# Layer norm apply split between VectorE and GpSimd, with filler matmuls between the waits of TensorE

## The chip, the cores and the metric

The kernel runs on all 8 cores of one Trainium2 chip. Each core computes 2 of the 16 sequences and no core talks to another. The metric is device microseconds (us) of the slowest core, as the median of several executions.

## The reference

```python
x = x + _layernorm(attn(_layernorm(x)), axis=-1)
x = x + _layernorm(ffn(_layernorm(x)), axis=-1)
# attn: q, k, v = x@Wq, x@Wk, x@Wv in 16 heads of 64; qf = relu(q@Wf+bf), kf = relu(k@Wf+bf)
#       kv = sum over the sequence of kf^T v; out = (qf@kv) / max(qf@sum(kf), 1e-6); out@Wo + bo
# ffn:  h = silu(x@w1*s1) * (x@w2*s2); h = gelu(h@h1*sh1); h = gelu(h@h2*sh2); h@w3*s3
```

x is [16, 2048, 1024] in float32, and the hidden size of the FFN is 4096. The tolerance allows bf16 in the matmuls.

## The kernel before, in words

Everything is feature-major: a tile is 512 tokens (TT), and its 1024 features lie as 8 chunks (NCH) of 128 partitions x 512 tokens. For each of the 2 sequences `emit_seq` does three things. Pass 1 (4 tiles): layer norm of x, K and V, the feature map kf, and the accumulation of kv. Pass 2 (4 tiles): layer norm of x again, Q, the normalizer, the output projection z, a second layer norm (of z, plus x, giving xp) and a third (of xp, giving xn); xp and xn go to HBM. Then `emit_ffn_window` twice (2 tiles each): w1/w2, h1, h2, w3, and for each tile h a last layer norm plus xp, giving the output.

So 40 layer norms run per core: 8 in pass 1, 24 in pass 2, 8 in the FFN. All of them are `ln_fm` (lines 298 to 354). Its steps, with the engine that does each:

- TensorE, lines 311 to 318: 8 matmuls with one output row (`onestat`) over the source and 8 over its squares `sq`, which ScalarE made before.
- VectorE and ScalarE, lines 321 to 334: the mean `msb`, the variance, Ln and Exp for 1/std, and from these the rows `r_bf` and `mr_bf` (1x512).
- TensorE, lines 337 to 340: two matmuls with `onesrow` that broadcast these rows to 128 partitions, in two PSUM banks (`psb` in the trace).
- VectorE, lines 343 to 350, the apply: per chunk a multiply and a subtract, and with `x_add` an add too. That is 16 instructions in a layer norm without `x_add` (24 of the 40) and 24 in one with it (the second of pass 2, and those of the FFN, 16 in all). One input of the multiply and of the subtract is the PSUM bank.

Every engine has its own in-order list of instructions. Order between engines is by counters: `pe`, `ve`, `se` for TensorE, VectorE and ScalarE, and one for each kind of DMA. `p.w(engine, counter, value)` waits. VectorE and ScalarE also wait for their own previous instruction. GpSimd issues DMAs only: the constants, the weights WA and WB, the bf16 copy `xbf` of the tile, and the weight slices `wc` of the FFN (two buffers, 1 MB each). SyncE issues the loads of x (`xb`), the stores of xp, xn and the output, and the loads of xn and xp for the FFN window (`xnw`, `xpr`). The first two weight slices of a window need only that the two buffers are free.

After the layer norm of pass 1 or the first of pass 2, TensorE waits for the whole apply (`ve_xa`) and then runs 8 groups of 8 chunk matmuls, each split in an upper and a lower half (`mm2`, lines 62 and 64). In pass 1 the kv matmuls of every chunk wait until all 8 kf activations are done (`se_kf`).

Of the kernel before, what the change touches and what calls it, by code (L numbers as in the profile page):

```python
# [6 lines left out]
F32 = mybir.dt.float32  # L7
BF16 = mybir.dt.bfloat16
# [17 lines left out]
class P:  # L26
# [110 lines left out]
def build_program(nseq=NSEQ, seq_tiles=SEQ_TILES, win_tiles=WIN_TILES):  # L137
# [27 lines left out]
    B0 = SC + 62 * KB  # L165
# [81 lines left out]
def _barrier(p, engines="TVSY", dma=()):  # L247
    cur = {k: p.c[k] for k in ("pe", "ve", "se")}
    own = {"T": "pe", "V": "ve", "S": "se"}
    for e in engines:  # L250
        for sem, v in cur.items():
            if own.get(e) != sem:
                p.w(e, sem, v)
        for dsem in dma:
            p.w(e, dsem, p.c[dsem])


def emit_all(p, dr, nseq, seq_tiles, win_tiles):
# [12 lines left out]
        "l3_ve": 0,  # L271
        "ltmp_ve": 0,
# [27 lines left out]

def ln_fm(p, st, bank_wait, bank_consumed, src_f32, src_bf, dst, stat_banks,
          x_add=None, src_ve=0):
# [5 lines left out]
    bank_wait(bs)  # L308
    p.w("T", "se", se_sq)
# [25 lines left out]
    ve_r = p.c["ve"]  # L335
    p.w("T", "ve", ve_r)
# [15 lines left out]
    bank_consumed(bm)  # L352
    bank_consumed(bs)
    return {"pe_stats": pe_stats, "pe_bc": pe_bc, "ve_end": p.c["ve"]}


def emit_seq(p, dr, st, s, seq_tiles, win_tiles, bank_wait, bank_consumed, out_dmas):
# [52 lines left out]
    for tile in range(seq_tiles):  # L410
# [17 lines left out]
        p.w("T", "dwA", st["wA_val"])  # L428
        p.w("T", "ve", ve_xa)
        kql = [t["kq"][:, oc * TT:(oc + 1) * TT] for oc in range(NCH)]  # L430
        for oc in range(NCH):
# [10 lines left out]
            p.w("S", "ve", st["l3_ve"])  # L442
            p.act(t["ltmp3"][:, :], ps[bA][:, :], AF.Identity)
# [11 lines left out]
        for sub in range(4):  # L455
            pairs = ((0, 1), (2, 3)) if sub % 2 == 0 else ((4, 5), (6, 7))
            for vh in range(2):
# [11 lines left out]
                p.w("S", "ve", st["l3_ve"])  # L469
                p.act(t["ltmp3"][:, :], ps[bA][:, :], AF.Identity)  # L470
# [8 lines left out]

        for c in range(NCH):  # L480
# [32 lines left out]
        st["xbuf_free"][b] = [("ve", p.c["ve"]), ("se", p.c["se"])]  # L513
# [23 lines left out]
    for tile in range(seq_tiles):  # L537
# [18 lines left out]
        p.w("T", "dwA", st["wA_val"])  # L556
        p.w("T", "ve", ve_xa)
        kql = [t["kq"][:, oc * TT:(oc + 1) * TT] for oc in range(NCH)]
        for oc in range(NCH):
# [10 lines left out]
            p.w("S", "ve", st["l3_ve"])  # L570
            p.act(t["ltmp3"][:, :], ps[bA][:, :], AF.Identity)
# [61 lines left out]
        p.w("S", "pe", st["sq_last_pe"])  # L633
        for oc in range(NCH):
# [10 lines left out]
            p.w("S", "ve", st["l3_ve"])  # L645
            p.act(t["ltmp3"][:, :], ps[bA][:, :], AF.Identity,
# [59 lines left out]
def emit_ffn_window(p, dr, st, s, w, seq_tiles, win_tiles, bank_wait, bank_consumed,  # L706
# [141 lines left out]
    for h in range(NH):  # L848
        fbf = [fl(ic, h) for ic in range(NCH)]
        p.w("S", "pe", st["sq_last_pe"])  # L850
        p.w("S", "ve", st["ltmp_ve"])
        for ic in range(NCH):
            p.act(t["sq"][:, ic * TT:(ic + 1) * TT], fbf[ic], AF.Square)
        xprl = [t["xpr"][:, h * 4096 + ic * TT: h * 4096 + (ic + 1) * TT]
# [14 lines left out]
def _prep_inputs(L0_attn_x, L0_attn_Wq, L0_attn_Wk, L0_attn_Wv, L0_attn_Wo,  # L869
# [43 lines left out]
    sh["bfrow"] = asc(np.concatenate([bfv, bfv])[None, :].astype(f32))  # L913
    sh["onestat"] = np.full((128, 1), 1.0 / D, f32)
# [31 lines left out]
```

How the kernel before makes its waits and increments, by code:

```python
    def _inc(self, ins, sem, n):  # L40
        if sem is None:
            return
        self.bump(sem, n)
        if ins is not None:
            ins.then_inc(self.S[sem], n)
# [1 line left out]
    def w(self, eng, sem, val):  # L47
        if val <= 0:
            return
        if self.E == eng:
            self.h.wait_ge(self.S[sem], val)
# [16 lines left out]
    def act(self, out, in_, func, bias=0.0, scale=1.0, sem="se"):  # L68
        ins = None
        if self.E == "S":
            if self.c["se"] > 0:
                self.h.wait_ge(self.S["se"], self.c["se"])
            ins = self.h.activation(out, in_, func, bias=bias, scale=scale)
        self._inc(ins, sem, 1)
# [1 line left out]
    def _vsync(self):  # L76
        if self.E == "V" and self.c["ve"] > 0:
            self.h.wait_ge(self.S["ve"], self.c["ve"])
```

## Time and profile before

| | us |
|---|---|
| median of 3 executions | 8279.21 (8267.47 to 8731.4) |
| profiled execution, its own time | 8260.96 |
| profiled execution, span of the slowest core | 8259.2 |
| spans of the 8 cores | 8236.2 to 8259.2 |
| busy on that core: PE / DVE / ACT / POOL | 6060.0 / 2196.1 / 1759.4 / 214.4 |

The profile names TensorE PE (its weight loads PEld), VectorE DVE, ScalarE ACT, GpSimd POOL and SyncE SP. The line of a row is often that of a helper, so the names of the tiles tell which step it is. The busy share of PE is an average over stages that are limited in different ways. In the timeline a row is start, duration, engine, line, operation, and in brackets the idle time before it and what ended that.

### The profile page before, as it was taken

How to read it: one execution, taken by the hardware profiler on the slowest of the kernel's cores; microseconds unless marked ns; L12 is line 12 of the kernel's file. 1: busy time of each engine (PE TensorE's matmuls, PEld its weight loads, DVE VectorE, ACT ScalarE, POOL GpSimd, SP SyncE). 2: the span in 40 equal slices, each digit the busy share in tenths (PEclk: the TensorE clock that was granted, in tenths of full speed). 3: DMA queues.
4: the chain of work that ended last, by engine and by line, in shares of the span. 5: the costliest groups of instructions: out<-in, count | busy, mean ns of one | idle time of the engine just before them, and what ended most of it. 6: DMA issues, size and time to landing. Idle time of an engine off the chain costs nothing.

```text
span 8259.2 us, 123751 instructions; the slowest of 8 cores (8236.2 to 8259.2 us)
## 1 busy us (share of the span) xinstructions
PE 6060.0 (73%) x50896; PEld 2916.0 (35%) x50896; DVE 2196.1 (27%) x3064; ACT 1759.4 (21%) x2717; POOL 214.4 (3%) x393
## 2 busy tenths in 40 slices
PE   4633336799996679999746333467999966799996
PEld 2211112355553334455322111123445522355553
DVE  2355543200002330000233555432000123200002
ACT  1222213211111321111112221232111113211111
POOL 0000000000000000000000000000000000000000
PEclk8666668999998889999866666689999988899998
DMA  3311012243443224444333110123434422244443
GB/s 67 62 36 41 16 36 42 57 77 73 77 91 79 42 52 77 78 77 77 72 77 66 32 41 16 36 42 62 77 73 78 98 67 46 52 77 77 77 77 77
DMA packets 106521, 511.40 MB, mean 62 GB/s; under 512 B 7600, under 2 KB 24048, under 8 KB 56816
## 3 DMA queue, kind: packets, MB, share of 16 engines
q0 software_dynamic: 76400, 402.82, 26.7%
q1 hardware_dynamic: 29568, 100.67, 3.4%
q8 instruction: 413, 6.77, 0.3%
q14 instruction: 140, 1.15, 0.1%
HBM read 864.23 MB, written 41.94 MB: 110 GB/s over the span
## 4 chain that ended last, share of the span: by engine, by line
PE 60%; DVE 19%; ACT 9%; DMA 7%; issue 4%; DVEq 1%; ACTq 0%; POOL 0%; SPq 0%; POOLq 0%
PE psb L62 51%; DVE ltmp L84 7%; ACT ltmp L73 5%; DMA wc<-w_t 4%; PE psb L64 4%; PE psb L56 4%; DVE normsb L112 3%; ACT sq L73 2%; DVE xa L84 2%; DVE a L98 2%; DMA xbf<-x 1%; ACT vsb L73 1%; DVE y L84 1%; DVE xp L84 1%; DVE outt L84 1%
## 5 line engine op out<-in xcount | busy, mean ns | idle before, releaser
L62 PE MATMUL psb<-a,wc 64*128 64x512 bf16 x10240 | 2225.8, 378 | 50.1 <-DVE a L98 27.1
L64 PE MATMUL psb<-a,wc 64*128 64x512 bf16 x10240 | 2226.0, 378 | 0.0
L84 DVE TENSOR_TENSOR ltmp<-ltmp,psb 128x512 f32<-128x512 f32 x1152 | 791.6, 687 | 4245.4 <-ACT ltmp L73 4227.1
L62 PE MATMUL psb<-b,wc 64*128 64x512 bf16 x8192 | 1775.5, 377 | 12.0 <-ACT b L73 12.0
L64 PE MATMUL psb<-b,wc 64*128 64x512 bf16 x8192 | 1775.5, 377 | 0.0
L73 ACT ACTIVATE ltmp<-psb 128x512 f32<-128x512 f32 x1216 | 726.2, 597 | 3833.1 <-PE psb L64 3380.6
L62 PE MATMUL psb<-xnw,wc 64*128 64x512 bf16 x4096 | 984.8, 393 | 620.5 <-DMA wc<-w_t 393.3
L62 PEld LDWEIGHTS psb<-a,wc 64*128 64x128 bf16 x10240 | 965.5, 94 | 1149.1 <-issue 71.8
L62 PEld LDWEIGHTS psb<-b,wc 64*128 64x128 bf16 x8192 | 771.5, 94 | 855.2 <-issue 21.5
L64 PE MATMUL psb<-xnw,wc 64*128 64x512 bf16 x4096 | 988.0, 395 | 0.0
L64 PEld LDWEIGHTS psb<-a,wc 64*128 64x128 bf16 x10240 | 965.3, 94 | 0.0
L62 PEld LDWEIGHTS psb<-xnw,wc 64*128 64x128 bf16 x4096 | 383.8, 97 | 1161.2 <-issue 814.3
L64 PEld LDWEIGHTS psb<-b,wc 64*128 64x128 bf16 x8192 | 771.4, 94 | 0.0
L62 PE MATMUL psb<-xa,WA 64*128 64x512 bf16 x1024 | 262.8, 412 | 214.6 <-DVE xa L84 210.0
L64 PEld LDWEIGHTS psb<-xnw,wc 64*128 64x128 bf16 x4096 | 380.8, 98 | 0.0
L64 PE MATMUL psb<-xa,WA 64*128 64x512 bf16 x1024 | 263.6, 414 | 0.0
L56 PE MATMUL psb<-z,onestat 128*1 128x512 bf16 x128 | 55.5, 612 | 279.3 <-ACT sq L73 279.3
L56 PE MATMUL psb<-r_bf,onesrow 1*128 1x512 bf16 x40 | 23.2, 580 | 304.1 <-DVE mr_bf L105 304.1
L73 ACT ACTIVATE a<-ltmp,sh 128x512 bf16<-128x512 f32 x256 | 184.8, 722 | 260.1 <-DVE ltmp L84 260.1
L73 ACT ACTIVATE b<-ltmp,sh 128x512 bf16<-128x512 f32 x256 | 184.8, 722 | 257.2 <-DVE ltmp L84 257.2
L73 ACT ACTIVATE ltmp<-ltmp,s 128x512 f32<-128x512 f32 x256 | 184.7, 722 | 256.7 <-DVE ltmp L84 256.6
L62 PEld LDWEIGHTS psb<-xa,WA 64*128 64x128 bf16 x1024 | 97.4, 101 | 369.6 <-issue 300.7
(95 smaller groups left out, 3594.1 us busy)
## 6 DMA issues: line engine op xcount, KB each, us to landing
wc<-h_t POOLq DMA_DIRECT2D x256, 1024.0 KB, 8.8
wc<-w_t POOLq DMA_DIRECT2D x96, 1024.0 KB, 9.0
xb<-x SPq DMA_DIRECT2D x16, 2048.0 KB, 9.7
xbf<-x POOLq DMA_DIRECT2D x16, 1024.0 KB, 9.4
xp_hbm<-xp SPq DMA_DIRECT2D x8, 2048.0 KB, 10.0
xpr<-xp_hbm SPq DMA_DIRECT2D x8, 2048.0 KB, 15.2
out<-outt SPq DMA_DIRECT2D x8, 2048.0 KB, 6.9
xn_hbm<-xa SPq DMA_DIRECT2D x8, 1024.0 KB, 4.0
```

The source lines that it names most:

```text
L56: ins = self.h.matmul(out, lhsT, rhs, start=start, stop=stop)
L62: self.h.matmul(outA, lhsT[0:64, :], rhs[0:64, :], start=start, stop=stop, tile_position=(0, 0))
L64: ins = self.h.matmul(outB, lhsT[64:128, :], rhs[64:128, :], start=start, stop=stop, tile_position=(64, 0))
L73: ins = self.h.activation(out, in_, func, bias=bias, scale=scale)
L84: ins = self.h.tensor_tensor(out, in0, in1, op)
L98: ins = self.h.scalar_tensor_tensor(out, in0, scal, in1, op0, op1)
L112: ins = self.h.reciprocal(out, in_)
```

## The change

In `ln_fm` the two broadcast banks are first copied to SBUF as bf16 (`lrbc`, `lmrbc`) by VectorE, and the banks are free from there. The apply of the even chunks stays on VectorE and that of the odd chunks goes to GpSimd (`gtt`, counter `gp`), with scratch tiles of its own (`ltmp3`, `vsb2`). Whoever waited for the apply now waits for both counters. The barriers know `gp` too.

`weave` puts filler matmuls on TensorE (`mmwarm`: one output row, 512 columns, on a constant tile `warm512`, result unused): 3 after each of the 8 squares, 4 after each of three steps of the statistics, and, ahead of the K or Q matmuls, 4 after each of the 8 chunks of the apply. That is 24 + 12 in each layer norm and 32 more in 16 of them.

In pass 1 the kv matmuls of chunk c wait for the kf activation of chunk c alone.

```diff
+    def gtt(self, out, in0, in1, op, sem="gp"):
+        ins = None
+        if self.E == "G":
+            if self.c["gp"] > 0:
+                self.h.wait_ge(self.S["gp"], self.c["gp"])
+            ins = self.h.tensor_tensor(out, in0, in1, op)
+        self._inc(ins, sem, 1)
...
+def weave(p, bank_wait, wb, checkpoints, per=3):
+    t = p.t
+    bank_wait(wb)
+    for sem, v in checkpoints:
+        p.w("T", sem, v)
+        for _ in range(per):
+            p.mmwarm(t["ps"][wb][0:1, :], t["onestat"][:, 0:1], t["warm512"][:, :])
...
+    if warm_bank is not None and sq_ck:
+        weave(p, bank_wait, warm_bank, sq_ck, per=3)
     p.w("T", "se", se_sq)
...
+    if warm_bank is not None:
+        ck = [("ve", ve_v), ("se", p.c["se"]), ("ve", ve_r)]
+        weave(p, bank_wait, warm_bank, ck, per=4)
     p.w("T", "ve", ve_r)
...
     p.w("V", "pe", pe_bc)
+    p.vcopy(t["lrbc"][:, :], ps[bm][:, :])
+    p.vcopy(t["lmrbc"][:, :], ps[bs][:, :])
+    bank_consumed(bm)
+    bank_consumed(bs)
+    ve_bcs = p.c["ve"]
+    p.w("G", "ve", ve_bcs)
+    apply_ck = []
     for ic in range(NCH):
         srcm = src_f32[ic] if src_f32 is not None else src_bf[ic]
-        p.tt(t["ltmp"][:, :], srcm, ps[bm][:, :], ALU.mult)
-        if x_add is None:
-            p.tt(dst[ic], t["ltmp"][:, :], ps[bs][:, :], ALU.subtract)
+        if ic % 2 == 0:
+            p.tt(t["ltmp"][:, :], srcm, t["lrbc"][:, :], ALU.mult)
+            if x_add is None:
+                p.tt(dst[ic], t["ltmp"][:, :], t["lmrbc"][:, :], ALU.subtract)
+            else:
+                p.tt(t["ltmp2"][:, :], t["ltmp"][:, :], t["lmrbc"][:, :], ALU.subtract)
+                p.tt(dst[ic], t["ltmp2"][:, :], x_add[ic], ALU.add)
+            apply_ck.append(("ve", p.c["ve"]))
         else:
-            p.tt(t["ltmp2"][:, :], t["ltmp"][:, :], ps[bs][:, :], ALU.subtract)
-            p.tt(dst[ic], t["ltmp2"][:, :], x_add[ic], ALU.add)
+            p.gtt(t["ltmp3"][:, :], srcm, t["lrbc"][:, :], ALU.mult)
+            if x_add is None:
+                p.gtt(dst[ic], t["ltmp3"][:, :], t["lmrbc"][:, :], ALU.subtract)
+            else:
+                p.gtt(t["vsb2"][:, :], t["ltmp3"][:, :], t["lmrbc"][:, :], ALU.subtract)
+                p.gtt(dst[ic], t["vsb2"][:, :], x_add[ic], ALU.add)
+            apply_ck.append(("gp", p.c["gp"]))
...
         p.w("T", "dwA", st["wA_val"])
+        weave(p, bank_wait, 0, sn1["apply_ck"], per=4)
         p.w("T", "ve", ve_xa)
+        p.w("T", "gp", sn1["gp_end"])
...
-            p.w("T", "se", se_kf)
+            p.w("T", "se", kf_se[c])
```

What stands on the engines, at three places.

VectorE, the apply of the first layer norm of pass 1, before (`xb_68` is the tile of x, `xa` the normed tile, `psb` the banks):

```order
L105 CAST mr_bf<-msb 1x512 [waits ve]
L84 TENSOR_TENSOR ltmp<-xb_68,psb 128x512 [waits pe,ve]
L84 TENSOR_TENSOR xa<-ltmp,psb 128x512 [waits ve]
L84 TENSOR_TENSOR ltmp<-xb_68,psb 128x512 [waits ve]
L84 TENSOR_TENSOR xa<-ltmp,psb 128x512 [waits ve]
```

and now, with the same steps (line numbers are those of the changed kernel):

```order
L120 CAST mr_bf<-msb 1x512 [waits ve]
L120 CAST lrbc<-psb 128x512 [waits pe,ve]
L120 CAST lmrbc<-psb 128x512 [waits ve]
L99 TENSOR_TENSOR ltmp<-xb_72,lrbc 128x512 [waits ve]
L99 TENSOR_TENSOR xa<-ltmp,lmrbc 128x512 [waits ve]
```

Two copies came in, the pair stands 4 times instead of 8, and its second input is in SBUF.

GpSimd, the end of the last tile of pass 2 and the start of the FFN window, before (`xbf` is the bf16 copy of x, `wc` a weight slice):

```order
L125 DMA WA<-wq 128x8x1024 [waits pe]
L125 DMA WB<-wo 128x8x1024
L125 DMA xbf<-x 128x8x512 [waits pe] x3
L125 DMA wc_66<-w_t 128x4096
L125 DMA wc_67<-w_t 128x4096
L125 DMA wc_66<-w_t 128x4096 [waits pe]
```

and now:

```order
L64 TENSOR_TENSOR xp<-vsb_61,xb_73 128x512 [waits gp]
L64 TENSOR_TENSOR ltmp_59<-xp,lrbc 128x512 [waits ve,gp]
L64 TENSOR_TENSOR xa<-ltmp_59,lmrbc 128x512 [waits gp]
L140 DMA wc_70<-w_t 128x4096
L140 DMA wc_71<-w_t 128x4096
L140 DMA wc_70<-w_t 128x4096 [waits pe]
```

(between the third and the fourth row the pair for `xa` stands three times more). The first two slices of the window were issued right after the last `xbf`; now they stand behind every apply of pass 2, and likewise behind both layer norms of a window.

TensorE, the first layer norm, before:

```order
L56 MATMUL psb<-xbf,onestat 1x512 [waits dcon,dbf,se]
L56 MATMUL psb<-xbf,onestat 1x512 x7
L56 MATMUL psb<-sq,onestat 1x512 x8
L56 MATMUL psb<-r_bf,onesrow 128x512 [waits ve]
L56 MATMUL psb<-mr_bf,onesrow 128x512
L62 MATMUL psb<-xa,WA 128x512 [waits dwA,ve]
```

and now, from the statistics on:

```order
L56 MATMUL psb<-sq,onestat 1x512 x8
L72 MATMUL psb<-warm_55,onestat 1x512 [waits ve]
L72 MATMUL psb<-warm_55,onestat 1x512 x3
L72 MATMUL psb<-warm_55,onestat 1x512 [waits se]
L72 MATMUL psb<-warm_55,onestat 1x512 x3
L72 MATMUL psb<-warm_55,onestat 1x512 [waits ve]
L72 MATMUL psb<-warm_55,onestat 1x512 x3
L56 MATMUL psb<-r_bf,onesrow 128x512 [waits ve]
```

The last four filler matmuls wait for `mr_bf`, the same step that the broadcast waits for, and stand ahead of it.

## Rows read from the trace of the kernel before

**Rows 1.** The page: granted clock in 40 slices.
```profile
PEclk8666668999998889999866666689999988899998
```

**Rows 2.** Waits of PE: waited for, us in total, times, longest.
```profile
PE psb L56 <- DVE mr_bf L105: 304.1, 40, 15.8
PE psb L62 <- DVE xa L84: 210.0, 16, 13.5
PE psb L62 <- DMA xnw<-xn_hbm: 117.5, 4, 32.7
```

**Rows 3.** Timeline, pass 1, second tile: statistics, apply, first K matmul.
```profile
139.11 0.72 DVE L84 TENSOR_TENSOR kv<-kv,psb 128x129 f32<-128x129 f32 x2 [0.58 <-PE psb L56]
140.18 3.57 PE L56 MATMUL psb<-xbf,onestat 128*1 128x512 bf16 x8 [0.81 <-ACT sq L73]
146.73 0.68 DVE L105 COPY msb<-psb 1x512 f32<-1x512 f32 x1 [6.89 <-PE psb L56]
...
152.50 0.58 PE L56 MATMUL psb<-r_bf,onesrow 1*128 1x512 bf16 x1 [5.95 <-DVE mr_bf L105]
153.68 0.69 DVE L84 TENSOR_TENSOR ltmp<-xb,psb 128x512 f32<-128x512 f32 x1 [1.33 <-PE psb L56]
166.61 0.58 PE L62 MATMUL psb<-xa,WA 64*128 64x512 bf16 x1 [13.10 <-DVE xa L84]
```

**Rows 4.** Timeline, pass 2: apply of the second layer norm, then the third.
```profile
720.59 0.69 DVE L84 TENSOR_TENSOR ltmp<-z,psb 128x512 f32<-128x512 bf16 x1 [1.32 <-PE psb L56]
739.18 0.69 DVE L84 TENSOR_TENSOR xp<-ltmp,xb 128x512 f32<-128x512 f32 x1
751.67 3.57 PE L56 MATMUL psb<-z,onestat 128*1 128x512 bf16 x8 [31.26 <-ACT sq L73]
781.81 0.68 DVE L105 COPY msb<-psb 1x512 f32<-1x512 f32 x1 [4.32 <-DMA xn_hbm<-xa]
```

**Rows 5.** Groups by form: busy us, mean ns of one, idle before.
```profile
L84 DVE TENSOR_TENSOR outt<-ltmp,xpr 128x512 f32<-128x512 f32 x64 | 44.3, 692 | 6.7
L105 DVE CAST rbc<-psb 128x512 bf16<-128x512 f32 x64 | 44.2, 691 | 7.3 <-PE psb L56 0.9
L112 DVE RECIPROCAL normsb<-normsb 2x512 f32<-2x512 f32 x64 | 213.8, 3341 | 7.0 <-DVE normsb L91 0.5
```

**Rows 6.** Windows of pass 1: length, PE, PEld, DVE, ACT, POOL busy, granted clock, DMA.
```profile
124.00:126.00 2.00, 2.00 (x10) 0.93 (x10) 0.00 (x0) 0.60 (x1) 0.00 (x0) 0.50 0.00 0
144.00:146.00 2.00, 2.00 (x7) 0.65 (x6) 0.00 (x0) 0.00 (x0) 0.00 (x0) 0.55 1.02 289
146.00:148.00 2.00, 0.55 (x3) 0.04 (x1) 1.17 (x2) 0.00 (x0) 0.00 (x0) 1.00 1.03 389
```

**Rows 7.** Timeline, pass 2: Q matmuls at the low and at the high clock.
```profile
607.57 0.63 PE L62 MATMUL psb<-xa,WA 64*128 64x512 bf16 x1
608.00 0.63 PE L62 MATMUL psb<-xa,WA 64*128 64x512 bf16 x1
...
610.07 0.38 PE L62 MATMUL psb<-xa,WA 64*128 64x512 bf16 x1
...
610.29 0.38 PE L62 MATMUL psb<-xa,WA 64*128 64x512 bf16 x1
```

**Rows 8.** Windows of the FFN: a window's start, then the second weight pair.
```profile
2662.00:2664.00 2.00, 0.00 (x0) 0.00 (x0) 0.00 (x0) 0.00 (x0) 0.00 (x0) 0.50 1.05 366
2712.00:2714.00 2.00, 0.00 (x0) 0.00 (x0) 0.27 (x2) 1.32 (x2) 0.00 (x0) 0.50 1.10 229
```

**Rows 9.** Timeline: DMA issue and first matmul, at a window's start and at the second weight pair.
```profile
2658.55 1.68 SPq L125 DMA_DIRECT2D xnw<-xn_hbm  x2
2671.17 0.58 PE L62 MATMUL psb<-xnw,wc 64*128 64x512 bf16 x1 [32.70 <-DMA xnw<-xn_hbm]
...
2707.42 1.06 POOL L125 DMA_DIRECT2D wc<-w_t  x2 [127.70 <-PE psb L64]
2720.95 0.58 PE L62 MATMUL psb<-xnw,wc 64*128 64x512 bf16 x1 [14.07 <-DMA wc<-w_t]
```

More of the change, by code:

```diff
@@ L57, in mm, with gw, mmwarm @@
         self._inc(ins, sem, 1)
+    def gtt(self, out, in0, in1, op, sem="gp"):
[5 more added lines that the diff above has]
+        self._inc(ins, sem, 1)
+    def gw(self, sem, val):
+        self.w("G", sem, val)
+    def mmwarm(self, out, lhsT, rhs):
+        if self.E == "T":
+            self.h.matmul(out, lhsT, rhs, start=True, stop=True)
     def mm2(self, outA, outB, lhsT, rhs, start, stop, sem=None):
@@ L164, in build_program @@
     SC = 3584
-    B0 = SC + 62 * KB
+    B0 = SC + 64 * KB
     lay = [
@@ L182, in build_program @@
         ("ltmp3", [128, TT], F32, SC + 36 * KB),
+        ("lrbc", [128, TT], BF16, SC + 34 * KB),
+        ("vsb2", [128, TT], F32, SC + 62 * KB),
+        ("lmrbc", [128, TT], BF16, SC + 35 * KB),
         ("msb", [1, TT], F32, SC + 4 * KB),
@@ L247, in _barrier @@
 def _barrier(p, engines="TVSY", dma=()):
-    cur = {k: p.c[k] for k in ("pe", "ve", "se")}
-    own = {"T": "pe", "V": "ve", "S": "se"}
+    cur = {k: p.c[k] for k in ("pe", "ve", "se", "gp")}
+    own = {"T": "pe", "V": "ve", "S": "se", "G": "gp"}
     for e in engines:
@@ L271, in emit_all @@
         "l3_ve": 0,
+        "l3_gp": 0,
         "ltmp_ve": 0,
@@ L298, in emit_all @@
     p.w("Y", "dout", p.c["dout"])
+def weave(p, bank_wait, wb, checkpoints, per=3):
[5 more added lines that the diff above has]
+            p.mmwarm(t["ps"][wb][0:1, :], t["onestat"][:, 0:1], t["warm512"][:, :])
 def ln_fm(p, st, bank_wait, bank_consumed, src_f32, src_bf, dst, stat_banks,
-          x_add=None, src_ve=0):
+          x_add=None, src_ve=0, sq_ck=None, warm_bank=None):
     t = p.t
@@ L478, in emit_seq @@
                 bank_consumed(bB)
+        kf_se = [0] * NCH
         for c in range(NCH):
@@ L556, in emit_seq @@
         p.w("T", "dwA", st["wA_val"])
+        weave(p, bank_wait, 0, sn1["apply_ck"], per=4)
         p.w("T", "ve", ve_xa)
+        p.w("T", "gp", sn1["gp_end"])
         kql = [t["kq"][:, oc * TT:(oc + 1) * TT] for oc in range(NCH)]
@@ L633, in emit_seq @@
         p.w("S", "pe", st["sq_last_pe"])
+        zsq_ck = []
         for oc in range(NCH):
@@ L656, in emit_seq @@
             p.act(t["sq"][:, oc * TT:(oc + 1) * TT], zl[oc], AF.Square)
+            zsq_ck.append(("se", p.c["se"]))
         p.w("V", "dsp", p.c["dsp"])
         xpl = [t["xp"][:, ic * TT:(ic + 1) * TT] for ic in range(NCH)]
-        sn2 = ln_fm(p, st, bank_wait, bank_consumed, None, zl, xpl, (4, 5), x_add=xf, src_ve=p.c["ve"])
+        sn2 = ln_fm(p, st, bank_wait, bank_consumed, None, zl, xpl, (4, 5), x_add=xf,
+                    src_ve=p.c["ve"], sq_ck=zsq_ck, warm_bank=0)
         ve_xp = p.c["ve"]
-        st["xbuf_free"][b] = [("ve", ve_xp), ("se", p.c["se"])]
+        gp_xp = sn2["gp_end"]
+        st["xbuf_free"][b] = [("ve", ve_xp), ("se", p.c["se"]), ("gp", gp_xp)]
         load_entry(j + 2)
         p.w("Y", "ve", ve_xp)
+        p.w("Y", "gp", gp_xp)
         p.dma("Y", dr["xp_hbm"][s, tile], t["xp"][:, :], "dsp")
         p.w("S", "ve", ve_xp)
+        p.w("S", "gp", gp_xp)
         p.w("S", "pe", sn2["pe_stats"])
+        sq3_ck = []
         for ic in range(NCH):
@@ L857, in emit_ffn_window @@
         p.w("V", "dout", p.c["dout"])
-        ln_fm(p, st, bank_wait, bank_consumed, None, fbf, outl, (0, 1), x_add=xprl, src_ve=p.c["ve"])
+        ln_fm(p, st, bank_wait, bank_consumed, None, fbf, outl, (0, 1), x_add=xprl,
+              src_ve=p.c["ve"], sq_ck=sq4_ck, warm_bank=4)
         ve_out = p.c["ve"]
         p.w("Y", "ve", ve_out)
+        p.w("Y", "gp", p.c["gp"])
         tglob = w * win_tiles + h
```

39 lines of the change are left out of this document (29 added, 10 removed).

## The prediction

> **What bounds the kernel now.** Read the page first: the clock granted to TensorE is about 0.9 and more in the long FFN stretches and 0.6 in passes 1 and 2, two stretches of five or six slices [rows 1]. So the FFN runs near full speed, and the layer norms lie where TensorE mostly waits. The waits say for what [rows 2]: 210.0 us in 16 waits of some 13 us for `xa`, the applies ahead of K and Q; 304.1 us in 40 waits for `mr_bf`, the serial chain of small steps between statistics and broadcast, with whatever VectorE still had to finish ahead of it; 117.5 us in 4 waits for the window's `xnw`. The timeline then gives one layer norm as a serial chain [rows 3]: statistics from 140.18, first small step 146.73, broadcast 152.50, first multiply 153.68, first K matmul 166.61. The pitch of the apply is 0.79 us per instruction (153.68 to 166.61 holds 16 of them and 0.3 us of handover), so 12.67 us; the apply with `x_add` has 24, from 720.59 to 739.87, 19.0 us plus one late start [rows 4]. In every layer norm the next thing waits for the last chunk of it: K or Q, the squares on ScalarE, the store of xn, the output. VectorE's time here is therefore time of the kernel, and a faster apply would show in full.
>
> **The apply.** Removed from VectorE: 8 of 16, or 12 of 24 instructions. Added to it: two copies out of PSUM, nearest row 0.691 us each [rows 5], 0.79 with the gap, so 1.58. The kept instructions now have both inputs in SBUF; the row with that property (`outt`) is 0.692, the same as with PSUM [rows 5], so they get no cheaper: 8 x 0.79 = 6.3 us or 12 x 0.79 = 9.5. GpSimd gets as many. Its path decides, as it starts with VectorE, and whoever waits, waits for both. No row shows a tensor instruction on GpSimd. From below I bound its pitch p by VectorE's 0.79; from above by the dearest instruction on 512 elements, the reciprocal, 3.34 [rows 5]. GpSimd's own duration I put at 1.2, near the first end, since a multiply is not a reciprocal. But I do not expect the two engines to run side by side: both now read two operands from SBUF in each instruction, where VectorE read one, and I take them to alternate. One pair then costs 0.69 + 1.2 = 1.9 us, each engine's handover lying under the other's turn. So p = 1.9. An apply of 16 takes 1.58 + 8 x 1.9 = 16.8 us (+4.1), one of 24 takes 1.58 + 12 x 1.9 = 24.4 (+5.4). 24 x 4.1 + 16 x 5.4 = 185 us slower. That they alternate rests on no row.
>
> The Trainium skill has the rule for this: "SBUF — State Buffer", section "Who interferes with whom", says that a VectorE instruction with two SBUF inputs contends with a GpSimd instruction that reads SBUF, and that the loser waits for the whole instruction. No row here shows it, since GpSimd only issued DMAs. "GPSIMD Engine Reference", section "Performance versus the Vector engine", gives 4497 ns against 2293 for 2048 elements, a ratio of 1.96; an estimate by it is 692 x 1.96 = 1.36 us, with which the pair would be 2.05 and the whole kernel some 58 us slower than my sum.
>
> **The filler matmuls.** One costs 0.43 us at the low clock (granted 0.50, 1.2 GHz) and 0.22 at the high one (1.00, 2.4 GHz), by the steps between starts in [rows 7].
> (1) In the statistics chain the last 4 stand between `mr_bf` and the broadcast, on the path 40 times: 0.9 to 1.7 us. I take 1.3, less 0.2 for a broadcast that is sometimes at the higher clock: 40 x 1.1 = 44.
> (2) Ahead of K and Q the last 4 follow the last chunk: 1.3. They can spare the cold start, 7 steps from 607.19 to 610.07 at 0.43 instead of 0.22, 1.5 us [rows 7]; I count half of it. 16 x (1.3 - 0.75) = 9.
> (3) The 24 ahead of the statistics. In pass 1 the squares are done when kv ends, and 16 statistics matmuls take until 146.6 [rows 3]. The rows say that one-row matmuls do raise the clock, but only after 5 us: 0.55 in the window from 144, 1.00 from 146, after a start at 140.18 [rows 3, 6]. From 139.4 on: 12 matmuls at 0.43, 12 at 0.22, then 16 at 0.22 end at 150.6, 4.0 us later; the earlier kv start gives 0.9 back, 3 x 8 = +25. In the second layer norm of pass 2 TensorE comes hot from z and its fillers lie under the last square, so the statistics are cheaper: I take 1.2 us, 8 times, -10. The third and those of the FFN are hidden under squares (statistics started at 751.67 only because of ScalarE [rows 4]): -10 together. In the first layer norm of pass 2 they lie under the apply before and the store of xn, for which VectorE waits another 4.32 us [rows 4]: 0.
> Sum 44 + 9 + 25 - 20 = +58. The bounds: all at the high clock, (1) 0.4 x 40, (2) -0.6 x 16, (3) about -36, so -30; all at the low clock, 1.7 x 56 + 5 x 8 and 1.3 x 16 elsewhere, about +155.
>
> A rule speaks against me here. "TensorE: Matmul & The Clock Gate", section "HAM oscillation — how this bites in real kernels", wants idle gaps of the engine kept short so that the clock stays high, which is what the fillers do. Yet in pass 1 the row from 124 to 126 shows PE busy for 2.00 of 2.00 us with the small kf matmuls at a clock of 0.50 [rows 6], so being busy alone did not raise it. By the rule this term would be -30, by that row nearer +155; my sum stands between.
>
> **The weights of a window.** GpSimd's list is in order, and the first two slices of each window now stand behind its last apply. Before, they were long there and only `xnw` was awaited: 2658.55 to 2671.17, 12.6 us with the DMA engines full [rows 8, 9]. A pair of slices alone takes 13.5 us from issue to matmul, again with the DMA engines full [rows 8, 9], some 10.6 us of it at all sixteen, as I read the windows between 2709 and 2720. Both now start together: 10.6 us later at the second window, and some 6 at the first, where the store of xn leaves room at first. 2 x 10 + 2 x 6 = +32. Bounds: 0, if the two overlap after all, and 4 x 13.5 = 54. The loads of `xbf` are issued some 17 us later than before, and are needed only a tile later (80 us in pass 1): nothing.
>
> **Sum.** 185 + 58 + 32 = 275 on an own time of 8260.96, whose span is 8259.2: 8536. The median of the runs is 18 us above that execution, so 8550 (rounded from 8554). In terms of p: change = 24(1.58 + 8p - 12.67) + 16(1.58 + 12p - 19.0) + 90 = 384p - 455. It is nothing at p = 1.19, +2% at 1.62, -2% at 0.76.
>
> **Rivals.**
> (A) The engines run side by side, at GpSimd's own pace of 1.2 plus its handover, p = 1.3 (or up to 1.6). For it: VectorE's rows do not differ with the place of the input. Against: nothing in the trace tests it. 384 x 1.3 - 455 = +44, so 8323.
> (B) Faster: side by side, GpSimd as quick as VectorE (p = 0.79), and the fillers keep the clock up (-30 instead of +58). Place: the 40 applies and the start of each matmul group. 384 x 0.79 - 455 - 88 = -240, so 8039. It decides from p = 1.19 downwards, or 1.42 with the clock term. For it: every microsecond of the apply is exposed. Against: it needs the lower bound itself and the best clock at once.
> (C) GpSimd is slow, or is slowed beyond turns (duration 2.2, pair 2.9): 384 x 2.9 - 455 = +659, so 8938. For it: the upper bound lies even above; against: it is far from the rows of such multiplies.
> (D) The change does not split anything: had GpSimd to wait for VectorE's chunks, p would be 1.6 at once. The order shows only its own counter and the two copies, so I give it nothing of its own.
>
> **How the numbers follow.** About 2% is what a measurement of this kernel tells from no change, 165 us. The forecast (p from 1.62 to 2.4) has 0.51; C 0.14; A 0.27, of which nearly all lies within 2%, and mild forms of B 0.02 more; B in full 0.06. Slower 0.65, same 0.29, faster 0.06. The range runs from p = 1.22 (8290) to p = 2.67 (8850); its lower end takes in A. It leaves out B and C.
>
> **What would show it.** The GpSimd rows `ltmp<-xb,lrbc` from start to start: 1.9 us means alternation, with VectorE's rows of the apply no longer at a steady 0.79; 1.3 with VectorE done at half time means A. The wait of PE for `xa` would be about 17 us a time in place of 13. The wait for `wc` at a window's start would be new, 4 times. The granted clock in pass 1 would move above 0.6 if the fillers work, and the statistics after them run at a 0.22 step. The prediction is wrong if GpSimd's pitch is below 1.6, if VectorE keeps 0.79 beside it, or if passes 1 and 2 run at a clock near 1.

## The result and the profile after

| | before | changed |
|---|---|---|
| median of 10 executions each, side by side on one chip, us | 8275.95 (8261.91 to 8763.25) | 8913.03 (8450.95 to 9387.46) |
| ratio of their times | | 1.0224, 95% interval 1.0204 to 1.0243 |

The two medians can't be divided: in most executions of the changed kernel, its profiled one among them (cores 0 to 3), one die ran at a lower granted clock, which the ratio and every time below leave out. The three executions left of the ten took 8451 to 8462 us. So the kernel became 2.2% slower, some 185 us, where 8536 to 8550 was forecast from 8261. All rows below are of cores 4 to 7, and where nothing else is said, of core 4, which is compared with core 4 of before (span 8236.2 us, clock 0.857).

Spans and granted clock, changed kernel, cores 4 to 7:

```profile
core 4: 8390.2 us, clock 0.880
core 5: 8406.4 us, clock 0.879
core 6: 8430.2 us, clock 0.875
core 7: 8418.5 us, clock 0.875
```

The clock rose and the span rose with it. Core 4 lost 154 us. The timeline of the second tile of pass 1 shows most of how, against [rows 3] (first the end of the statistics and the broadcast; columns as there):

```profile
144.10 7.14 PE L72 MATMUL psb<-warm,onestat 128*1 128x512 bf16 x24
151.08 1.89 PE L56 MATMUL psb<-xbf,onestat 128*1 128x512 bf16 x8
152.81 1.89 PE L56 MATMUL psb<-sq,onestat 128*1 128x512 bf16 x8
154.87 0.68 DVE L120 COPY msb<-psb 1x512 f32<-1x512 f32 x1 [10.27 <-PE psb L56]
...
158.76 3.29 PE L72 MATMUL psb<-warm,onestat 128*1 128x512 bf16 x8 [0.34 <-ACT vsb L88]
160.08 0.41 DVE L120 CAST mr_bf<-msb 1x512 bf16<-1x512 f32 x1
161.97 0.39 PE L56 MATMUL psb<-r_bf,onesrow 1*128 1x512 bf16 x1
```

Before, 8 statistics matmuls took 3.57 us [rows 3], now 1.89: they run at the high clock. But the 24 fillers ahead of them take 7.14 us. And from the start of `mr_bf` to the first work on the broadcast banks (162.75 below) it is 2.67 us where it was 1.74: the last four fillers lie between.

Then the apply, VectorE and GpSimd:

```profile
162.75 0.69 DVE L120 CAST lrbc<-psb 128x512 bf16<-128x512 f32 x1 [2.25 <-PE psb L56]
163.54 0.69 DVE L120 CAST lmrbc<-psb 128x512 bf16<-128x512 f32 x1
164.34 0.69 DVE L99 TENSOR_TENSOR ltmp<-xb,lrbc 128x512 f32<-128x512 f32 x1
164.46 1.59 POOL L64 TENSOR_TENSOR ltmp<-xb,lrbc 128x512 f32<-128x512 f32 x1 [71.85 <-DVE lmrbc L120]
165.14 1.45 DVE L99 TENSOR_TENSOR xa<-ltmp,lmrbc 128x512 bf16<-128x512 f32 x1
166.19 1.42 POOL L64 TENSOR_TENSOR xa<-ltmp,lmrbc 128x512 bf16<-128x512 f32 x1
166.70 1.46 DVE L99 TENSOR_TENSOR ltmp<-xb,lrbc 128x512 f32<-128x512 f32 x1
167.75 1.41 POOL L64 TENSOR_TENSOR ltmp<-xb,lrbc 128x512 f32<-128x512 f32 x1
168.25 1.45 DVE L99 TENSOR_TENSOR xa<-ltmp,lmrbc 128x512 bf16<-128x512 f32 x1
...
175.89 1.16 POOL L64 TENSOR_TENSOR xa<-ltmp,lmrbc 128x512 bf16<-128x512 f32 x1 [0.49 <-POOL ltmp L64]
178.15 0.39 PE L77 MATMUL psb<-xa,WA 64*128 64x512 bf16 x1
```

Read the durations, not only the starts. VectorE's first multiply takes 0.69, as it started before GpSimd had anything to do; from the second on each takes 1.45. GpSimd's first takes 1.59, the later ones 1.41 to 1.42, and the last, alone, 1.16. Both advance by 1.56 per instruction (165.14, 166.70, 168.25 and 166.19, 167.75). That reads as taking turns: an engine at its own pace would not change its duration when the other stops. From 162.75 to 177.05 (175.89 and its 1.16) the apply takes 14.3 us, where core 4 took 12.6 before.

The waits of PE (waited for, us in total, times, longest), against [rows 2]:

```profile
PE psb L77 <- DMA wc<-w_t: 394.4, 28, 15.2
PE psb L77 <- DMA xnw<-xn_hbm: 171.4, 4, 48.4
PE psb L72 <- DVE vsb L113: 161.8, 40, 12.6
PE psb L72 <- DVE xa L99: 87.3, 43, 4.5
```

Before, `mr_bf` was awaited for 301.5 us and `xa` for 210.1 on this core. Now only 2.9 us are left for `mr_bf` and 87.3 for `xa`, because the fillers wait in place of the broadcast and of the K and Q matmuls (the rows with L72), step by step, and their own time counts as busy. A busy PE is therefore no sign of progress here. The wait for `xnw` grew from 116.6 on this core to 171.4, and the timeline at the second window's start shows why, against [rows 9]:

```profile
2698.24 1.26 POOL L64 TENSOR_TENSOR outt<-vsb,xpr 128x512 f32<-128x512 f32 x1 [0.45 <-POOL vsb L64]
2699.45 1.13 POOL L140 DMA_DIRECT2D wc<-w_t  x2
2700.16 2.02 SPq L140 DMA_DIRECT2D xnw<-xn_hbm  x2
2726.86 0.58 PE L77 MATMUL psb<-xnw,wc 64*128 64x512 bf16 x1 [48.43 <-DMA xnw<-xn_hbm]
```

The weight slices are issued right behind the last apply instruction of GpSimd, together with `xnw`, and it is 26.7 us to the first matmul where it was 12.6. The wait is put down to `xnw`, but what was issued later than before is `wc`. Both go through the same DMA engines, whose busy share is 0.93 to 1.07 in each 5 us from 2700 to 2720.

The 154 us of core 4, term by term, from the timelines of all 40 layer norms and 4 windows (the applies as medians, the step after `mr_bf` as a mean):

| term | forecast | measured |
|---|---|---|
| apply without `x_add`, 24 times: 12.57 to 14.2 us | +98 | +39 |
| apply with `x_add`, 16 times: 18.93 to 20.85 | +86 | +31 |
| `mr_bf` to the first use of the broadcast, 40 times: 1.74 to 2.68 | +44 | +38 |
| first step of the last layer norm to VectorE's second product of w1 and w2, 4 windows: 179.9 to 237.3 in sum, less the terms above | +32 | +47 |
| everything else (fillers elsewhere, the higher clock, weights of later slabs), as what is left | +14 | -1 |
| sum (forecast rounded as there) | +275 | +154 |

Core 4 was the fastest core of the profiled execution. In four other executions the slowest core stands 48 to 67 us above the fastest (before: 23.0 in the profiled one). That wider spread is the rest of the 185 us, and the part that was not forecast at all.

### The profile page after: what moved, and what is told of

It reads as the page before. It is cut to its first block, busy times and chain, and to the rows that moved or that the text cites. A ratio compares the mean times of both kernels' runs of the same rounds, so it can differ in the third digit from the quotient of the medians.

```text
span 8931.1 us, 128759 instructions; the slowest of 8 cores (8390.2 to 8931.1 us)
## 1 busy us (share of the span) xinstructions
PE 7108.3 (80%) x52840; PEld 3220.2 (36%) x52848; DVE 2257.4 (25%) x2760; ACT 1758.9 (20%) x2717; POOL 771.4 (9%) x778
## 3 DMA queue, kind: packets, MB, share of 16 engines
q14 instruction: 144, 1.18, 0.0%
## 4 chain that ended last, share of the span: by engine, by line
PE 69%; DVE 11%; DMA 7%; ACT 5%; POOL 3%; issue 3%; another core or an unknown queue 1%; DVEq 0%; ACTq 0%; POOLq 0%; SPq 0%
PE psb L77 57%; PE psb L79 4%; DMA wc<-w_t 4%; PE psb L72 4%; PE psb L56 3%; DVE ltmp L99 3%; ACT ltmp L88 3%; DVE normsb L127 2%; POOL ltmp L64 1%; DVE xa L99 1%; DMA xnw<-xn_hbm 1%; ACT sq L88 1%; DVE a L113 1%; POOL vsb L64 1%
## 5 line engine op out<-in xcount | busy, mean ns | idle before, releaser
L77 PE MATMUL psb<-a,wc 64*128 64x512 bf16 x10240 | 2461.4, 406 | 50.4 <-DMA wc<-h_t 37.0
L79 PE MATMUL psb<-a,wc 64*128 64x512 bf16 x10240 | 2461.5, 406 | 0.0
L77 PE MATMUL psb<-b,wc 64*128 64x512 bf16 x8192 | 1966.1, 405 | 12.0 <-ACT b L88 12.0
L79 PE MATMUL psb<-b,wc 64*128 64x512 bf16 x8192 | 1966.2, 405 | 0.0
L99 DVE TENSOR_TENSOR ltmp<-ltmp,psb 128x512 f32<-128x512 f32 x1024 | 704.6, 688 | 4697.5 <-ACT ltmp L88 4671.2
L77 PE MATMUL psb<-xnw,wc 64*128 64x512 bf16 x4096 | 1055.9, 419 | 640.1 <-DMA wc<-w_t 405.8
L77 PEld LDWEIGHTS psb<-a,wc 64*128 64x128 bf16 x10240 | 1024.3, 100 | 1308.1 <-issue 69.5
L77 PEld LDWEIGHTS psb<-b,wc 64*128 64x128 bf16 x8192 | 819.3, 100 | 1005.5 <-issue 22.1
L72 PE MATMUL psb<-warm,onestat 128*1 128x512 bf16 x1952 | 624.4, 477 | 697.0 <-ACT sq L88 294.1
L79 PE MATMUL psb<-xnw,wc 64*128 64x512 bf16 x4096 | 1057.8, 420 | 0.0
L79 PEld LDWEIGHTS psb<-a,wc 64*128 64x128 bf16 x10240 | 1024.2, 100 | 0.0
L77 PEld LDWEIGHTS psb<-xnw,wc 64*128 64x128 bf16 x4096 | 410.4, 102 | 1219.8 <-issue 802.6
L79 PEld LDWEIGHTS psb<-b,wc 64*128 64x128 bf16 x8192 | 818.9, 100 | 0.0
L72 PEld LDWEIGHTS psb<-warm,onestat 128*1 128x1 bf16 x1952 | 173.0, 95 | 1142.3 <-issue 1088.9
L140 POOL DMA_DIRECT2D wc<-h_t x256 | 135.3, 529 | 3920.1 <-PE psb L79 3885.1
L79 PEld LDWEIGHTS psb<-xnw,wc 64*128 64x128 bf16 x4096 | 408.8, 103 | 0.0
```

Source lines behind the costliest of these rows:

```text
L72: self.h.matmul(out, lhsT, rhs, start=True, stop=True)
L77: self.h.matmul(outA, lhsT[0:64, :], rhs[0:64, :], start=start, stop=stop, tile_position=(0, 0))
L79: ins = self.h.matmul(outB, lhsT[64:128, :], rhs[64:128, :], start=start, stop=stop, tile_position=(64, 0))
L99: ins = self.h.tensor_tensor(out, in0, in1, op)
L140: ins = self.h.dma_start(out=out, in_=in_)
```

## The experiments

The theory on hand after the result: the two engines take turns when both read two operands from SBUF (some 70 us), the fillers cost some 64 us, and the late weight slices some 47. The rivals were that GpSimd's instruction takes 1.56 us by itself, and that fillers or weights cost nothing and the loss lies elsewhere. The time given for a kernel is its lowest, 8450.95 for the changed one; before had 8258 to 8262 as its lowest beside all of them. Single kernels move by 10 to 20 us through the waits for the later weight slices (`wc<-w_t` 383 to 421 us in total over all of these kernels, and not in step with any edit), so differences below that are read from the rows alone.

**No filler matmuls at all.**

```diff
 def weave(p, bank_wait, wb, checkpoints, per=3):
+    return
     t = p.t
```

> The changed kernel (about 8455 us) without any filler matmul and without their waits. Theory 1 (the fillers cost more than the clock gives): in the trace of the changed kernel the last step of the statistics chain to the first work of the apply went from 1.74 to some 2.6 us in each of 40 layer norms (36 us), and the pass 1 tiles carry some 3.5 us more each that the apply does not explain (28 us): without fillers 8390 us, broadcast step back at 1.74. Rival (the fillers pay for themselves, since the K, Q and statistics matmuls start at the high clock): 8455 us or more.

8405.32, against 8450.95: 46 us less. The step from `mr_bf` to the broadcast is back at 1.74, the applies stay at 14.2 and 20.85, and the windows too (PE's wait for `xnw` 173.7). So applies and windows owe nothing to the fillers. The number needs care: on the slowest core it is 46 us, but core 4 in this profile spans 8399.2 against 8390.2, with 20 us more waiting for later weight slices (414.8). The gain lies mostly in the spread between cores, 8384 to 8404 now. Passes 1 and 2 by themselves (from the start to the first w1 matmul, and from the last output of the first sequence to the next such matmul) take 2443 and 2447 us on cores 4 and 5 of the changed kernel, and 2425 to 2432 on cores 4 to 7 of this one. So where the spread plays no part, the fillers cost some 16 us in the passes: the matmuls that they speed up give back much of the 38.

**Fillers alone**, with the apply of before (the kernel before plus `weave` and the kf wait).

```diff
-        if ic % 2 == 0:
-            p.tt(t["ltmp"][:, :], srcm, t["lrbc"][:, :], ALU.mult)
...
+        p.tt(t["ltmp"][:, :], srcm, ps[bm][:, :], ALU.mult)
+        if x_add is None:
+            p.tt(dst[ic], t["ltmp"][:, :], ps[bs][:, :], ALU.subtract)
```

> The changed kernel with the apply of before: all chunks on VectorE, reading PSUM, no copies, nothing on GpSimd but DMAs. Fillers and the earlier kv start stay. Theory 1: the split and the weights queued behind it cost some 70 + 50 us, so 8335 us. Rival (the fillers are nearly all of the loss): 8430 us or more.

Ratio 1.0055 (1.0014 to 1.0095), 8287.8 at the lowest against 8261.08: the fillers cost some 27 us by the lowest times and 45 by the ratio, with no split anywhere. That is 47 less than the 8335 expected: without the split the wide spread between cores is gone too (8269 to 8292). Passes 1 and 2 take 2362 us in the mean of the 8 cores, 15 more than before (2347). The kf wait, which is in this kernel too, changes nothing that could be measured by itself (below). The page of this kernel shows that the fillers do what they are for, the granted clock in passes 1 and 2 up from 0.6 to 0.7 or 0.8 [rows 1], 0.888 in the mean:

```profile
PEclk9877768999998889999878777789999988899998
```

and in its list of spans:

```profile
core 4: 8281.1 us, clock 0.888
```

Clock is gained and time lost. It is the cleanest test of the argument for the fillers, and it speaks against them.

**VectorE reads the broadcast from PSUM again**, GpSimd from its copies. The two banks are therefore free only after the apply, as before; all else is as in the changed kernel.

```diff
-            p.tt(t["ltmp"][:, :], srcm, t["lrbc"][:, :], ALU.mult)
+            p.tt(t["ltmp"][:, :], srcm, ps[bm][:, :], ALU.mult)
...
-                p.tt(dst[ic], t["ltmp"][:, :], t["lmrbc"][:, :], ALU.subtract)
+                p.tt(dst[ic], t["ltmp"][:, :], ps[bs][:, :], ALU.subtract)
```

> The changed kernel, but the even chunks on VectorE read the broadcast rows in PSUM again (one SBUF operand in multiply and subtract); GpSimd reads the SBUF copies as in the changed kernel. Same number of instructions on each engine. Theory 1 (the two engines take turns because both read two operands in SBUF): VectorE's pitch in the apply falls from 1.56 to 0.79, GpSimd's to its own pace of 1.15 to 1.3, total about 8335 us. Rival (GpSimd's own pace is 1.56 whatever VectorE reads): VectorE at 0.79, GpSimd still at 1.56, total 8455 us.

8357.99, 93 us less and 23 above what was expected, from a single execution whose cores lie between 8283.5 and 8356.4. The rows decide it. Its timeline, same tile:

```profile
161.25 0.69 DVE L99 TENSOR_TENSOR ltmp<-xb,psb 128x512 f32<-128x512 f32 x1
161.37 1.15 POOL L64 TENSOR_TENSOR ltmp<-xb,lrbc 128x512 f32<-128x512 f32 x1 [70.97 <-DVE lmrbc L120]
162.04 0.69 DVE L99 TENSOR_TENSOR xa<-ltmp,psb 128x512 bf16<-128x512 f32 x1
162.65 1.16 POOL L64 TENSOR_TENSOR xa<-ltmp,lmrbc 128x512 bf16<-128x512 f32 x1
163.96 1.15 POOL L64 TENSOR_TENSOR ltmp<-xb,lrbc 128x512 f32<-128x512 f32 x1
...
166.79 0.69 DVE L99 TENSOR_TENSOR xa<-ltmp,psb 128x512 bf16<-128x512 f32 x1
```

VectorE is at 0.69 with a step of 0.79 and done at half time; GpSimd is at 1.15 with a step of 1.30. One operand moved from SBUF to PSUM undoes the contention of the multiplies and subtracts. The add of `x_add` still has both operands in SBUF on both engines, and there it comes back, in the groups of the same kernel (count | busy, mean ns):

```profile
L64 POOL TENSOR_TENSOR xa<-ltmp,lmrbc 128x512 bf16<-128x512 f32 x96 | 110.9, 1155 | 14.7 <-POOL ltmp L64 1.4
L99 DVE TENSOR_TENSOR outt<-ltmp,xpr 128x512 f32<-128x512 f32 x32 | 42.1, 1317 | 3.3
L64 POOL TENSOR_TENSOR outt<-vsb,xpr 128x512 f32<-128x512 f32 x32 | 44.6, 1394 | 4.9 <-POOL vsb L64 0.4
```

**All chunks on GpSimd.**

```diff
-        if ic % 2 == 0:
+        if ic < 0:
             p.tt(t["ltmp"][:, :], srcm, t["lrbc"][:, :], ALU.mult)
```

> The changed kernel with all 8 chunks of the apply on GpSimd, VectorE idle there: GpSimd's own pitch by itself. Theory 1 (1.56 us is a pair of turns): pitch 1.15 to 1.25, so applies of 20.8 and 30.4 us, about 8765 us. Rival (1.56 is GpSimd's own pitch): applies of 26.5 and 39 us, about 9040 us.

8851.78, spans 8801 to 8850. With VectorE idle, GpSimd's own pace is exact:

```profile
175.58 1.15 POOL L64 TENSOR_TENSOR xa<-ltmp,lmrbc 128x512 bf16<-128x512 f32 x1
176.88 1.15 POOL L64 TENSOR_TENSOR ltmp<-xb,lrbc 128x512 f32<-128x512 f32 x1
```

1.30 from start to start, not the 1.15 to 1.25 expected, and that is the miss of 87 us: twice as many instructions, each with the 0.15 between one and the next. The rival, 1.56 on its own, falls. The add of `x_add` takes GpSimd 1.26 by itself (1262 ns in the mean, both operands f32), against 1.52 in the changed kernel.

**The first weight pair of a window issued ahead of the last applies.**

```diff
+        if tile == seq_tiles - 1:
+            ffn_slice_dma(p, st, dr, "w1_t", 0)
+            ffn_slice_dma(p, st, dr, "w2_t", 0)
         p.w("V", "dsp", p.c["dsp"])
...
+    if (w + 1) * win_tiles < seq_tiles:
+        ffn_slice_dma(p, st, dr, "w1_t", 0)
+        ffn_slice_dma(p, st, dr, "w2_t", 0)
     p.w("V", "dxr", dxr_val)
```

> The changed kernel (about 8455 us) with the first pair of weight slices of each FFN window issued ahead of the applies on GpSimd, as it stood before. In the trace the time from the last layer norm's first step to the first w1 result grew from 42, 48, 41, 48 us to 55, 65, 52, 65, of which the apply and the broadcast explain some 2.5 each: 47 us. Theory 1 (the slices come late and share the DMA engines with xnw): 8408 us, and the four waits for xnw back to about 117 us in sum. Rival (xnw itself is late for another reason, since SyncE now waits for GpSimd too): 8455 us.

8411.89, 39 us less. Its wait for `xnw`:

```profile
PE psb L77 <- DMA xnw<-xn_hbm: 126.9, 4, 35.1
```

44.5 us less than in the changed kernel, about the window term of 47. From the first step of the last layer norm to the second product of w1 and w2 it is 45.3, 52.4, 45.0 and 51.1 us in the four windows, from 55.4, 65.0, 52.0 and 64.9. Core 4 of this profile ran at a mean clock of 0.832, so its span says nothing; these rows are mostly waits for DMAs. The fastest core of the 8411.89 execution spans 8342.8, and 8390.2 is the least of any core of the changed kernel: 47 us less.

**Without the four fillers between `mr_bf` and the broadcast.**

```diff
-        ck = [("ve", ve_v), ("se", p.c["se"]), ("ve", ve_r)]
+        ck = [("ve", ve_v), ("se", p.c["se"])]
```

> The changed kernel without the 4 filler matmuls between mr_bf and the broadcast, the other fillers kept. Theory 1 (they stand on the path 40 times at 0.9 us): 8419 us, the step from mr_bf to the apply back from 2.6 to 1.5 to 1.74 us. Rival (the matmuls before them are late anyway, so PE only works off the earlier eight): the step stays above 2 us, and the total at 8445 us or more.

8400.33, 51 us less, more than the 32 expected; the step is back at 1.65 us in the mean (1.3 to 2.1), from 2.68, which explains 41. The rest is within what a single kernel moves by. Core 4 alone is only 17 us shorter (8373.6), but in this execution it has stretches at a granted clock of 0.81 that it does not have in the profile of the changed kernel (see the spread between cores, below).

**Only the 24 fillers ahead of each statistics.**

```diff
-    if warm_bank is not None:
+    if False:
         ck = [("ve", ve_v), ("se", p.c["se"]), ("ve", ve_r)]
...
-        weave(p, bank_wait, 0, sn1["apply_ck"], per=4)
```

> The changed kernel with only the 24 fillers ahead of the statistics; the 12 in the statistics chain and the 32 ahead of K or Q are gone. Theory 1 (these 24 cost in pass 1 what they give elsewhere, the loss is in the others): 8405 us, as without any filler (e1). Rival (they are the loss, being the most on the path of pass 1): 8440 us or more.

8422.21, between the two expectations, 17 above the kernel without any. With 421.2 us its waits for later slices were the longest of all, so the sign of this part stays open; no gain is shown.

**The kf wait by chunk, alone, in the kernel before.**

```diff
-            p.w("T", "se", se_kf)
+            p.w("T", "se", kf_se[c])
```

> The kernel before with nothing but the kv matmuls' wait by chunk. Theory 1: the 0.9 us that PE waits for the last kf activation goes, 8 times: 8263 us against 8270, the same within noise. Rival (kv is then held by its PSUM banks and by VectorE, and nothing is gained): 8270 us.

8257.41 against 8258.38: nothing that can be measured, though 7 was expected; with one such execution, 7 us could hide.

**A version that uses what was found.** No fillers; TensorE broadcasts twice, once into the two banks that VectorE reads at once, and once into two others, which ScalarE copies to `lrbc` and `lmrbc`; GpSimd gets 2 of 8 chunks, 3 with `x_add`; the first weight pair early.

```diff
+    cm, cs = (4, 5) if bm == 0 else (0, 1)
+    p.mm(ps[cm][:, :], t["onesrow"][:, :], t["r_bf"][:, :], start=True, stop=True, sem="pe")
+    p.mm(ps[cs][:, :], t["onesrow"][:, :], t["mr_bf"][:, :], start=True, stop=True, sem="pe")
+    p.act(t["lrbc"][:, :], ps[cm][:, :], AF.Identity)
+    p.act(t["lmrbc"][:, :], ps[cs][:, :], AF.Identity)
+    gset = (1, 4) if x_add is None else (1, 4, 6)
...
-        if ic % 2 == 0:
-            p.tt(t["ltmp"][:, :], srcm, t["lrbc"][:, :], ALU.mult)
+        if ic not in gset:
+            p.tt(t["ltmp"][:, :], srcm, ps[bm][:, :], ALU.mult)
```

> A version made from what the first runs showed: no fillers; the broadcast is made a second time in two other PSUM banks, ScalarE copies those to SBUF, VectorE starts at once and reads PSUM; GpSimd takes 2 of 8 chunks (3 with x_add); first weight slices issued early; kv waits by chunk. With pitches of 0.79 on VectorE and 1.30 on GpSimd, an apply lasts 9.5 us (12.57 before) and 14 (18.93 before): 24 x 3.0 + 16 x 4.9 = 150 us under the kernel before, so about 8120 us. Rival (what is taken off the apply comes back in another wait): 8200 us or more.

8158.04, 100 us less than before, though 38 more than the 8120 expected. Its timeline, with the copies off the path, then two of its waits:

```profile
147.26 0.41 DVE L120 CAST mr_bf<-msb 1x512 bf16<-1x512 f32 x1
149.01 0.69 DVE L99 TENSOR_TENSOR ltmp<-xb,psb 128x512 f32<-128x512 f32 x1 [1.33 <-PE psb L56]
151.45 1.14 POOL L64 TENSOR_TENSOR ltmp<-xb,lrbc 128x512 f32<-128x512 f32 x1 [71.32 <-DVE ltmp L99]
...
157.72 0.69 DVE L99 TENSOR_TENSOR xa<-ltmp,psb 128x512 bf16<-128x512 f32 x1
158.90 0.58 PE L77 MATMUL psb<-xa,WA 64*128 64x512 bf16 x1 [9.22 <-DVE xa L99]
```

```profile
PE psb L77 <- DVE xa L99: 148.6, 16, 9.6
PE psb L56 <- DVE mr_bf L120: 250.3, 40, 9.0
```

9.4 us from first multiply to last result, in place of 12.6, and 15.3 in place of 18.9 with `x_add` (14 was expected: where the adds meet, GpSimd's take 1.42 to 1.44 and VectorE's 1.13 to 1.18). 24 x 3.2 + 16 x 3.6 = 134 us by the applies, and PE's wait for `xnw` fell from 116.6 to 101.0. Of that, 100 us show in the end time; what took the rest back was not traced.

**The same again, with more executions, and the same with the fillers put back.**

> The same kernel as e7_best, for more executions: e7 gave 8158 us once. Theory 1 (the apply was exposed time and is now shorter): 8158 us again, 1.3% under the kernel before. Rival (8158 was a lucky execution): 8200 us or more.

8159.39, ratio to before 0.9854 (0.9766 to 0.9942): faster, by 0.6% to 2.3%, so whether by as much as 2% is open. The lowest times give 1.2% (8159.39 against 8259.97).

```diff
 def weave(p, bank_wait, wb, checkpoints, per=3):
-    return
     t = p.t
```

> e7_best with all the filler matmuls of the changed kernel. Theory 1 (the fillers cost some 45 us wherever they stand, as e2 showed against the kernel before): 8203 us. Rival (with the apply shorter the clock lives through it, and the fillers pay): 8158 us or less.

8195.43, ratio to before 0.9900 (0.9854 to 0.9946): 36 us more than without, at a mean clock of 0.888 on core 4 in place of 0.860:

```profile
core 4: 8192.0 us, clock 0.888
```

```profile
core 4: 8129.1 us, clock 0.860
```

The first line is with the fillers, the second without. This is the third pair of kernels, after the fillers alone and the kernel without any: by the lowest times the fillers cost 27, 46 and 36 us. In passes 1 and 2 by themselves they cost 15, 16 and 34 (2299 against 2265 here, means of the 8 cores). The 46 is the weakest of them, as most of it is spread.

## Why the prediction was right, and where it was off

The forecast had the sign, the range and the mechanism; its size was 90 us too large. The term of the applies was 115 too large and that of the fillers some 20, while the weights were 15 too small and the spread between cores, 31, was missing. So the total came nearer than its largest term deserved, and that is luck. With the measured 1.56 the prediction's own formula gives 384 x 1.56 - 455 = +144 us, or 1.7%, less than the 2% that it set for a difference that can be told; core 4 lost 154, or 1.9%. That the slowest core lost 2.2% took the spread, which nothing in the prediction foresaw.

- **The engines take turns.** Right, and now shown: durations of 1.45 beside GpSimd, 0.69 without it, and 0.69 again as soon as one operand comes from PSUM. When it was forecast it rested on no row, as was said, only on where the operands lie. "SBUF — State Buffer", section "Who interferes with whom", of the Trainium skill said so, and this case agrees, with 0.69 against 1.45.
- **The pair was put at 1.9 us. This is the term that failed.** GpSimd's duration, guessed at 1.2, is 1.15 (the estimate of 1.36 named beside it was further off). But the pair takes 1.56, not the sum of 0.69 and 1.15. By the prediction's own sign (wrong if the pitch is below 1.6) this price failed, narrowly, and its band of 1.62 to 2.4 missed; the durations, and not the pitch, carry the turns. In the rows, GpSimd's first multiply ends at 166.05 and VectorE's waiting one at 166.59, 0.54 later; GpSimd's next, already waiting, ends 1.02 after that. So, as these rows read, only 0.54 and 1.02 of the two durations exclude each other, and some 0.15 of each lies beside the other's turn. "SBUF — State Buffer", section "Summary: rules for kernel authors", of the Trainium skill says that the second one to issue fully blocks until the first finishes. That is in this case somewhat too strong: 1.84 by it, 1.56 measured. By the prediction's own formula the applies cost 384 x 1.56 - 545 = 54 us. Measured were 70; GpSimd's adds are at 1.52 where its subtracts are at 1.41, which is at least part of the difference. Forecast were 185.
- **The fillers, forecast +58.** Measured 46 by taking them away (most of it spread), 27 to 45 by adding them to before, 36 in the best version. Part (1), the four on the path, is 38 to 41 by the step and 51 by the end time, forecast 44. Part (3) has the right form (24 fillers of 7.14 us, then statistics at the high clock, 151.08 to 154.7), but its value can't be told from noise. The bound of -30, by which the clock pays for the fillers, did not come true: with the fillers alone the clock rose from 0.857 to 0.888 and the time with it. That bound was also too low by the prediction's own prices, as it took 0.4 us for part (1), whose cheapest price was given as 0.9.
- **The weights of a window, forecast +32, measured +47.** The mechanism is right by the rows and by the early issue that gives 44.5 back. Every window was put too low: 10.3 and 9.3 us in the first window of a sequence, where 6 was forecast for the room that the store of xn leaves, and 13.5 and 13.7 in the second, where 10 was.
- **The kf wait** was put at 0.9 x 8; nothing of it could be measured.
- **Rival A** (side by side, step 1.3) falls for the changed kernel by VectorE's 1.45. But its number, 1.30, was GpSimd's own pace to the hundredth, and with the operand in PSUM it is what happens: 8358. Rivals B and C fall with the same rows.
- **Not foreseen: the spread between cores.** In the changed kernel stretches of passes 1 and 2 run at a granted clock of 0.81 on some cores, where core 4 has 1.00 in the same place. Windows (length, PE, PEld, DVE, ACT, POOL busy, granted clock, DMA), core 6 and then core 4:

```profile
188.00:191.00 3.00, 3.00 (x26) 1.30 (x24) 0.69 (x1) 1.05 (x2) 0.00 (x0) 0.81 1.17 186
...
188.00:191.00 3.00, 2.86 (x29) 1.28 (x24) 1.34 (x2) 1.04 (x2) 0.00 (x0) 1.00 0.00 0
```

By the records of the granted clock, core 6 has 245 us at 0.81 and core 7 241, core 6's all in the passes of the first sequence; cores 4 and 5 have none, and in the passes neither has any core of before, of the fillers alone, of the best version in its first run or of that version with fillers. Core 2 of the same execution, which took 8931.1 us, has 3648 us of it in all. Up to the first w1 matmul core 6 takes 24 us longer than core 4 (1250 against 1226), of the 40 between their spans. An estimate from these rows: had all 245 us been matmuls, 46 would be lost to 0.81. The version without the last four fillers has 207 to 341 us of it on all 8 cores, yet ends at 8400. That the end time loses some 31 us more than core 4 does is measured; that the 0.81 stretches are the cause is argued from the 24 us, and why this kernel gets them stays open.

## What to carry to other kernels

Before work goes from VectorE to GpSimd, look at where both find their operands: with two in SBUF on both sides the pair took 1.56 us and the split lost, with one of VectorE's in PSUM they ran side by side at 0.79 and 1.30. The split then won some 1.2%, with 2 or 3 of 8 chunks on GpSimd, the copies on ScalarE, the weights issued early and no fillers; what each of these gives by itself in that version was not measured. An engine that issues DMAs in order is no free engine: put the loads ahead of its new work. Fillers that raise TensorE's clock must be priced by the time they take on the chain, not by the clock; here they cost 27 to 46 us in three pairs of kernels, and 15 to 34 in the passes alone.

## What the runs showed of the hardware that was not expected

- The turns of two contending instructions overlap by some 0.3 us a pair: 1.56 where the durations add up to 1.84.
- A VectorE instruction with one SBUF operand and one in PSUM is not touched at all by GpSimd beside it (0.687 to 0.69 with and without), and GpSimd not by it (1.15 in both).
- By itself GpSimd's tensor instruction on 512 elements takes 1.15 us with a bf16 row as its second operand (1.67 times VectorE's 0.69), 1.26 for the add of two f32 tiles (VectorE 0.692), and 0.15 from its end to the next start.
- A third level of the granted clock, 0.81, stands in passes 1 and 2 of the first sequence for some cores of a die (6 and 7, some 245 us) and not for others (4 and 5) at the same distance from their starts; it is also the level at which core 2 spends 3648 of 8931 us.
